# First convolution ahead of the gate centring, its bias added last, and four pieces of VectorE's set-up reordered

**Profile.** How to read it: one execution, slowest core, us unless ns; L and a number is a source line. 1 busy time by engine, 2 the same in 40 slices (tenths; PEclk the granted TensorE clock), 3 DMA queues, 4 the chain that set the end, 5 groups by cost and what they waited for, 6 DMA issues and landing times.

```text
span 593.2 us, 10905 instructions
## 1 busy us (share of the span) xinstructions
PE 490.9 (83%) x3134; PEld 437.6 (74%) x3134; DVE 375.8 (63%) x1652; ACT 333.4 (56%) x838; POOL 301.5 (51%) x203
## 2 busy tenths in 40 slices
PE   4899998899999999999999999999675676663300
PEld 4688897688999999999999998898664676652200
DVE  5677789976667997767779976779942223221100
ACT  1666665546677767666676778876443443433200
POOL 2000000000266666766667666677766676777775
PEclk9999999989999999999999999999889778986555
DMA  6112111052244436444444464445364434333332
GB/s 222 41 52 54 41 43 37 7 166 57 58 82 78 68 29 147 82 78 78 89 76 61 52 128 76 71 69 91 30 130 62 55 52 56 33 32 29 34 29 25
DMA packets 64219, 40.08 MB, mean 68 GB/s; under 512 B 7244, under 2 KB 63906, under 8 KB 63906
## 3 DMA queue, kind: packets, MB, share of 16 engines
q0 software_dynamic: 26624, 12.07, 22.2%
q1 hardware_dynamic: 37537, 27.33, 16.8%
HBM read 20.93 MB, written 18.45 MB: 66 GB/s over the span
## 4 chain that ended last, share of the span: by engine, by line
PE 58%; POOL 14%; issue 10%; DMA 8%; DVE 6%; ACT 1%; SPq 1%; POOLq 1%; ACTq 0%; DVEq 0%
POOL out L357 14%; PE bank L546 13%; PE bank L417 8%; PE bank L505 7%; DMA out<-y,tab_idx 7%; PE bank L476 6%; PE bank L460 4%; PE bank L583 4%; PE bank L564 4%; PE bank L446 4%; PE bank L492 3%; PE bank L386 3%; PE bank L433 2%; DMA w_sb<-in_L_ffn_w 1%; POOLq L250 1%
## 5 line engine op out<-in xcount | busy, mean ns | idle before, releaser
L357 POOL DMA_INDIRECT out<-y,tab_idx x192 | 298.2, 1553 | 280.2 <-issue 202.9
L546 PE MATMUL bank<-pick,xn 128*128 128x184 f32 x768 | 135.3, 335 | 8.0 <-DVE pick L1110 8.0
L546 PEld LDWEIGHTS bank<-pick,xn 128*128 128x128 f32 x768 | 130.0, 203 | 8.6 <-DVE pick L1110 8.6
L739 ACT ACTIVATE y<-bank,tab_gate 128x128 f32<-128x128 f32 (+1 forms) x192 | 56.2, 363 | 74.6 <-DMA out<-y,tab_idx 72.1
L1119 DVE SCALAR_TENSOR_TENSOR gelu_in<-u_sq,u 128x368 f32<-128x368 f32 x64 | 34.5, 540 | 82.0 <-ACT u_sq L720 82.0
L386 PE MATMUL bank<-bias_rows,chooser 96*128 96x384 bf16 (+1 forms) x128 | 45.0, 351 | 49.4 <-ACT y L739 47.4
L417 PE MATMUL bank<-w_tok_sb,xT 128*128 128x128 f32 x576 | 71.1, 279 | 0.0
L417 PEld LDWEIGHTS bank<-w_tok_sb,xT 128*128 128x128 f32 x576 | 70.3, 196 | 1.0 <-issue 0.2
L701 ACT ACTIVATE xgT<-bank 128x368 f32<-128x368 f32 x64 | 29.9, 478 | 69.0 <-PE bank L546 69.0
L1110 DVE TENSOR_SCALAR pick<-chosen,token_of_row 128x736 f32<-128x736 f32 x96 | 54.0, 618 | 13.0 <-DMA chosen<-slots_scratch 13.0
L583 PE MATMUL bank<-w_sb,hidT 128*128 128x128 f32 (+1 forms) x384 | 58.8, 294 | 0.0
(11 more groups left out here) (106 smaller groups left out, 681.5 us busy)
## 6 DMA issues: line engine op xcount, KB each, us to landing
chosen<-slots_scratch SPq DMA_DIRECT2D x32, 368.0 KB, 4.0
xT<-in_x SPq DMA_DIRECT2D x32, 187.5 KB, 3.3
out<-h SPq DMA_DIRECT2D x32, 128.0 KB
out<-y,tab_idx POOLq DMA_INDIRECT x192, 3.3
w_sb<-in_L_ffn_w SPq DMA_DIRECT2D x2, 1024.0 KB, 6.4
out<-h SPq DMA_DIRECT2D x32, 58.5 KB
slots_scratch<-slots SPq DMA_DIRECT2D x4, 69.0 KB, 2.6
w_tok_sb<-in_L_tok_weight SPq DMA_DIRECT2D x1, 192.0 KB, 2.5
```

The costliest lines, as they stand in the source:

```text
L357: pool.indirect_dma_start(out=out_rows, out_offset=bass.IndirectOffsetOnAxis(ap=tab_idx[group % 2][0:n, tt, expert:expert + 1], axis=0), i ...
L546: last = mm(ps_f[part][:, i * QUAD * CAP:(i + 1) * QUAD * CAP].rearrange("p (e s) -> p e s", e=QUAD), xn2[:, n // PAIRS % XN2_GROUPS, n % ...
L739: last = A(y[half][f % 2][0:n, tt, :], ps_y[0:n, tt * P:(tt + 1) * P], ACT.Copy, scale=tab_gate[group % 2][0:n, tt, expert:expert + 1])
```

**Starting point.**

| | us |
|---|---|
| median of 3 runs | 599.28 (595.48 to 599.71) |
| profiled execution | 594.97 |
| its span | 593.2 |
| TensorE matmuls busy | 490.9 (83%) |
| VectorE busy | 375.8 (63%) |
| ScalarE busy | 333.4 (56%) |
| GpSimd busy | 301.5 (51%) |

**Computes.**

```python
x = relu(einsum('btf,of->bto', windows_of_3(x), w_tok) + bias_tok)
h = x + attention(layernorm(x), W_qk, W_v, b_v)      # scores + (j-i)*0.5, causal softmax
n = layernorm(h)
affinity = softmax(einsum('bsd,de->bse', n, gate_weight)).transpose(0, 2, 1)
gating, index = top_k(affinity, 46)
x_in = take_along_axis(n[:, None], index[..., None], axis=2)
x_e = gelu(x_in @ w1 + b1) @ w2 + b2
out = h.at[index].add(gating[..., None] * x_e)
```

**Change tried.** TensorE runs the convolution of item 0 ahead of `centre_gate`; in it the first tap of each tile opens the accumulation, and the bias is added as the last product of each tile, so that the bias is waited for behind the three taps of tile 0. ScalarE runs the ReLU of item 0 ahead of its copy of the gate. On VectorE, the clearing of `bank[0]` and `ps_y` with the memsets behind it moves ahead of the split of the first biases; the copy and the split of the gate's bias move from the set-up to the end of step 22; `prepare_ffn` (16 tables of `chooser`, the halved b1) moves from step 2 to step 26.

```diff
--- before.py
+++ after.py
@@ -399,8 +399,8 @@
                 mm(ps_y[0:BROWS, E:2 * E], b_v_sb[:, :].broadcast_to([P, BROWS]), gate, start=True, stop=True) \
                     .then_inc(v_gate_done, 1)
 
-            def convolve(b):
-                if not 0 <= b < B:
+            def convolve(b, begin=False):
+                if not 0 <= b < B or begin != (b == 0):
                     return
                 pe.wait_ge(x_loaded[b % X_BUFS], b // X_BUFS * 16 + 16)
                 if (b - 5) % G == 0 and 0 < b - 5 <= B:
@@ -408,14 +408,19 @@
                 bank_free((relu_done, b - 1, B))
                 if b == 0:
                     pe.wait_ge(w_tok_loaded, 16)
-                    pe.wait_ge(bias_ready, 1)
-                    pe.wait_ge(chooser_ready, 1)
                     pe.wait_ge(vec_setup, 3)
-                add_bias(ps_x, 0)
+                if b > 0:
+                    add_bias(ps_x, 0)
                 for tt in range(TILES):
                     for k in range(CTX):
                         last = mm(ps_x[:, tt * P:(tt + 1) * P], xT[b % X_BUFS][:, tt * P + k:tt * P + k + P],
-                                  w_tok_sb[:, k, :], start=False, stop=(k == CTX - 1), skip_group_check=True)
+                                  w_tok_sb[:, k, :], start=(b == 0 and k == 0), stop=(b > 0 and k == CTX - 1), skip_group_check=True)
+                    if b == 0:
+                        if tt == 0:
+                            pe.wait_ge(bias_ready, 1)
+                            pe.wait_ge(chooser_ready, 1)
+                        last = mm(ps_x[:, tt * P:(tt + 1) * P], chooser[:, 0, :], bias_rows[:, 0:D], start=False, stop=True,
+                                  skip_group_check=True)
                 last.then_inc(conv_done, 1)
 
             def transpose_xn(b):
@@ -584,6 +589,7 @@
                               start=False, stop=True, skip_group_check=True)
                 last.then_inc(ffn2_done[half], 1)
 
+            convolve(0, begin=True)
             centre_gate()
 
             def step(j):
@@ -615,8 +621,8 @@
             def flat(t):
                 return t.rearrange("p a b -> p (a b)")
 
-            def relu(b):
-                if not 0 <= b < B:
+            def relu(b, begin=False):
+                if not 0 <= b < B or begin != (b == 0):
                     return
                 act.wait_ge(conv_done, b + 1)
                 if b >= H_BUFS:
@@ -740,6 +746,7 @@
                              scale=tab_gate[group % 2][0:n, tt, expert:expert + 1])
                 last.then_inc(y_ready[half], 1)
 
+            relu(0, begin=True)
             act.wait_ge(gate_centred, 1)
             A(w_all[:, D + E:D + 2 * E], ps_y[:, 0:E], ACT.Copy).then_inc(gate_copied, 1)
 
@@ -816,8 +823,6 @@
                 dve.wait_ge(bias_split, start + 4)
                 V.tensor_copy(bias_rows[rows(2), cols], bias_left[1][rows(2), cols]).then_inc(ready, 1)
 
-            dve.wait_ge(bias_loaded, 16 * PARTS)
-            split_bias(slice(0, D), 0, bias_ready)
             V.memset(bank[0][:, :], 0.0).then_inc(vec_setup, 1)
             V.memset(ps_y[:, :], 0.0).then_inc(vec_setup, 1)
             for i in range(MV_BUFS):
@@ -825,15 +830,18 @@
             V.memset(v[:, :, :, 0:1], 1.0)
             last = V.memset(rstd_h2[:, :, :, :], 1.0)
             last.then_inc(vec_setup, 1)
+            dve.wait_ge(bias_loaded, 16 * PARTS)
+            split_bias(slice(0, D), 0, bias_ready)
             dve.wait_ge(pool_setup, 4)
             V.tensor_scalar(dist[:, :, :], dist[:, :, :], SLOPE, None, ALU.mult).then_inc(vec_setup, 1)
             V.tensor_copy(token_of_row[:, :], token_of_row_i[:, :]).then_inc(vec_setup, 1)
 
-            dve.wait_ge(v_gate_done, 1)
-            V.tensor_copy(bias_raw[:, D:D + E], ps_y[0:BROWS, E:2 * E]).then_inc(bias_split, 1)
-            V.tensor_copy(w_all[:, D:D + E], ps_y[:, 0:E]).then_inc(v_gate_copied, 1)
-            dve.wait_ge(bias_split, 5)
-            split_bias(slice(D, D + E), 5, bias_ready)
+            def split_gate():
+                dve.wait_ge(v_gate_done, 1)
+                V.tensor_copy(bias_raw[:, D:D + E], ps_y[0:BROWS, E:2 * E]).then_inc(bias_split, 1)
+                V.tensor_copy(w_all[:, D:D + E], ps_y[:, 0:E]).then_inc(v_gate_copied, 1)
+                dve.wait_ge(bias_split, 5)
+                split_bias(slice(D, D + E), 5, bias_ready)
 
             def prepare_ffn():
                 choose_biases(2, BIASES)
@@ -1129,7 +1137,7 @@
                                        ALU.add, ALU.mult).then_inc(hid_ready[half], 1)
 
             def step(j):
-                if j == 2:
+                if j == 26:
                     prepare_ffn()
                 scale_logits(group_at(j - 26))
                 add_distance(j - 24, 0)
@@ -1183,6 +1191,8 @@
                 top_k(group_at(j - 27), 16)
                 top_k(group_at(j - 26), 2)
                 centre(j - 22)
+                if j == 22:
+                    split_gate()
                 top_k(group_at(j - 27), 17)
                 top_k(group_at(j - 26), 3)
```

**Estimate beforehand.** The prediction took the start-up to be bound by the order in which TensorE gets its first work; first transposes 2.8 us earlier, with no slack after, gave 599.3 - 2.8 = 596.5 us, range 591.5 to 600.5 us.

**Outcome.**

| | before | after |
|---|---|---|
| median of 12 runs each, us | 599.48 (595.48 to 602.18) | 596.64 (593.31 to 602.59) |
| profiled execution, us | 594.97 | 593.31 |
| its span, us | 593.2 | 591.5 |
| TensorE matmuls busy, us | 490.9 | 496.0 |
| VectorE busy, us | 375.8 | 374.7 |

A forecast was written before the change was run, and what follows sets the result against it.

The forecast's parts named there:

- a shift of 2.8 us: At the start-up: the first transposes come near 16.2 us instead of 19.05 us, and this arrives in full at the end.
- the order in which TensorE gets its first work: At the start-up: the first convolution, freed from the gate products, ends near 9.2 us instead of 13.0 us, gaining 3.8 us.
- the wait of the row sums for the FFN loads: On VectorE at the start-up: item 0's row sums, waiting until 14.42 us before, gain 4.7 us.
- The sum: Start-up times: convolution from near 4 to 9.2 us, gate products 1.7 us, second convolution from 11.0 us, first transposes 16.2 us.
- 601 us: Total time if the waits behind the scatters in the last stage grew by a tenth; slower by over 1% had 0.06.
- the 4.2 us between the three times: Spread of three earlier times of the kernel, larger than the forecast gain; a bad draw of it would give 606 us.
- No slack from there to the end: From the first transposes on, TensorE, then the scatter chain, sets the time, so the 2.8 us shift arrives in full.
- The moved VectorE work vanishes in waits: At step 26: the 1.45 us of VectorE work moved there disappears in waits like the 1.02 us for the attention sums.
- The strongest way to the other side: Last stage: the shifted phase lengthens TensorE's 44.3 us of waits behind the scatters; a tenth more gives about 601 us.

**Why the prediction was right, and which steps missed.**

The time forecast was 596.5 us, from a shift of 2.8 us; 596.64 us and a ratio of 0.9954 (2.7 us) were measured. The direction and the size of the end hold; two of the steps to them do not.

**The main cause.** The main cause of the 2.7 us is that VectorE no longer holds item 0's row sums behind the 2 MB of FFN weights, so that earlier work ahead of them can count. The prediction put the order in which TensorE gets its first work first, and gave the wait of the row sums for the FFN loads as a second gain beside it. The second is the condition of the first. With `prepare_ffn` alone put back to step 2, and the convolution still ahead, the kernel took 1.002 times the kernel before (1.000 to 1.004): VectorE stood 6.56 us for the FFN weights, the first row sums came at 14.67 us, and the first transposes waited for the rows normalised from them until 19.18 us, where the kernel before has them at 19.05 us. In the profile of the kernel before the two chains end together, TensorE's third convolution at 18.97 us (16.80 + 2.17 us) and the normalised rows at 18.99 us (17.73 + 1.26 us):

```profile
16.80 2.17 PE L417 MATMUL bank<-w_tok_sb,xT 128*128 128x128 f32 x18
...
17.73 1.26 ACT L633 ACTIVATE xn<-h,off,rstd_x 128x128 f32<-128x128 f32 x3 [1.24 <-DVE off L921]
```

So neither alone could be shortened there with more than some 0.2 us of gain: where the rows are ready in time, the transposes start 2.01 us behind the start of the third convolution (13.50 and 15.51 us after the change), which would be 18.81 us here.

**What else counts, and how much.** Taking only that wait away from the kernel before gave 0.9977 (0.9953 to 1.0002). All of VectorE's moves without TensorE's new order gave 0.9947 (0.9919 to 0.9974), as much as the whole change: with the bank cleared early the gate products started at 5.76 us in place of 7.30 us, and that alone brought the convolution 1.5 us forward. So with the wait gone either the clearing or the new order was enough for a time like that of the whole change. The convolution ahead ends 2.5 us earlier than by the clearing (ReLU at 9.30 us against 11.77 us), but then the gate products follow. In the two traces in which the first convolution is slow throughout and the second at full speed, the first transposes come at 15.51 us with it and at 17.58 us without. Of the 3.54 us between the profiles of before and after, that gives 2.1 us to the order and 1.5 us to VectorE's moves, from one trace each. The times don't show the 2.1 us: 0.9954 with the order and 0.9947 without; and on one chip the kernel with the order but the late clearing had a median 1.4 us lower than the one with the early clearing alone, with ranges that overlap. With the convolution ahead, the clearing put back lost nothing (0.9929), nor did the gate's bias split (0.9949), whose trace, with a slow second convolution, cannot show what the split would cost beside a fast one. What the order adds stays open between none and about 2 us.

**The sum.** The first convolution was to begin near 4 us, to wait for the bias until 6.1 us and to end near 9.2 us: 3.71, 5.99 and about 9.3 us were measured, all within 0.3 us. The gate products were to take 1.7 us, the second convolution to start at 11.0 us and the first transposes at 16.2 us: in the profiled execution these were 1.2, 10.50 and 15.51 us. There the clock rose during the gate products; where it stayed low, in the kernel with the clearing put back, they took 1.7 us and the second convolution started at 11.04 us. The term that was mis-sized is TensorE's clock. The sum took the first convolution at 209 ns a pass and every later one at 120 ns, as the trace of before shows them (3.76 and 2.17 us for 18 passes). In four of the six further profiles the second convolution still took 3.95 to 4.05 us, and three kernels with the same order of TensorE's work up to there had their first transposes at 15.51, 17.86 and 17.93 us. With the old order, too, they came at 19.05 us in the kernel before and, with both convolutions slow, at 21.02 us in the one from which only the FFN wait was taken. The shift of 3.54 us that the two profiles show is therefore what one pair of executions happened to show; a pair with both convolutions slow has 3.1 us (21.02 us against 17.93 us with the order changed). That the forecast 2.8 us came so near the measured 2.7 us is partly luck: the slow second convolution, which adds about 1.9 us in either order, was on neither side of the sum, and how often each kernel meets it is not shown. A smaller slip changes nothing: 601 us and the 4.2 us between the three times are 605 us, and the prediction has 606 us.

**No slack from there to the end.** This held. With the start held back by 15.1 us the time rose by 15.5 us (the interval is 1.5 us to each side), and the stretch from the first transposes to the last group's routing took 390.1 to 390.6 us in seven of the eight profiles, the exception being the one in which the clock fell.

**The moved VectorE work vanishes in waits.** It held: the 1.45 us of it start at 32.88 us, and TensorE's transposes of the items around it keep their distance of 7.86 us.

**The strongest way to the other side**, longer waits behind the scatters, did not come as a slower kernel. At 460 to 594 us TensorE's waits were 36.7 us in the profile after and 44.3 us in the one before, though that stretch begins at a later point of the work after the change. The last stage itself was 1.5 us longer after the change (138.6 and 137.1 us), but it took 136.8 to 139.2 us in the eight profiles without regard to the start, and the kernel held back by 15.1 us had the shortest. Its variation of 2.4 us is nearly as large as the gain and is one reason why single executions of the two kernels overlap; it does not account for the whole 9.3 us between the shortest and the longest run of the changed kernel.

**What to carry to other kernels.**

A start-up has several chains that meet at the first steady work; before pulling one forward, ask on every engine what stands in program order ahead of its own first useful instruction. A wait for a big load that nothing needs yet is a cheap thing to move, and here, until it had gone, the other moves were worth nothing. When the gain wanted is a few microseconds at the start, take it from start times in several traces, since one trace shows only one of the moments at which the clock may rise.

**What the runs showed of the hardware.**

TensorE's clock rose at a different moment in executions with the same work of TensorE. The changed kernel and the one with the clearing of the banks put back have the same work up to the second convolution, starting at 3.71 and 3.74 us, and ran that convolution in 2.17 and 4.05 us; the gate product at about 9.9 us took 0.40 us in the one and 0.61 us in the other, which was at full speed only from between 15.1 and 15.9 us on. The kernel with the FFN wait put back started at 3.70 us and had 4.01 us. With the order of before the same is seen: the kernel before and the one with that wait alone taken away started their first products at 7.30 and 7.26 us, and their second convolutions took 2.17 and 4.04 us. By the two lengths these are the levels of 2.4 and 1.2 GHz. The profile's granted clock does not show this first stretch: it reads 1.00 in it. The windows of the kernel with the clearing put back:

```profile
12.00:15.00 3.00, 3.00 (x15) 2.79 (x14) 2.18 (x15) 0.00 (x0) 0.00 (x0) 1.00 0.68 277
15.00:18.00 3.00, 2.33 (x21) 2.27 (x21) 1.54 (x10) 1.64 (x4) 0.00 (x0) 1.00 0.25 67
```

In the first of them 15 matmul passes fill 3.00 us, in the second 21 fill 2.33 us, both beside 1.00. So at the start the durations have to be read, not the granted clock. The Trainium skill, in "TensorE: Matmul & The Clock Gate", Part 1, says that the engine begins at 1.2 GHz until activity releases it, and that the same kernel shows a different number of slow matmuls from run to run; these traces agree, as far as different kernels with the same work can: 18 slow passes of convolution in one profile and 36 in the other.

In one trace the low level came back near the start: in the kernel with the FFN wait put back the granted clock was 0.50 at 22 to 24 us, after TensorE had been busy 2.6 us of the 5.0 us from 17.0 to 22.0 us, and the scores of item 0 took 2.93 us in place of 1.57 us.
